# Two attention layers in split precision: the low parts of the q and k weights subtracted ahead of the softmax mask

## What was changed

In ten slots the four low parts of a weight block (`split_pair`) are subtracted at the begin of VectorE's slot, ahead of `shift_scores`, in place of behind `normalise`. The values are the same. The fourth block of layer 1's plain weights (`LAST_PLAIN`) stays in its place, and the block of `LOW_AT_ONCE` too.

```diff
@@ -1215,6 +1215,9 @@
                 r = round_of(k, p)
                 within, _ = v_tiles(k, p)
                 seven = r is not None and not plain(k + 1)
+                in_front = divmod(pair - 1, PAIRS)
+                if in_front in LATE and in_front not in LOW_AT_ONCE:
+                    split_pair(*LATE[in_front])
                 shift_scores(pair)
                 if (k, p) == (STAGES, 1):
                     for half in range(2):
@@ -1223,9 +1226,6 @@
                     add_side(r)
                 if pair >= 2:
                     normalise(pair - 2)
-                in_front = divmod(pair - 1, PAIRS)
-                if in_front in LATE and in_front not in LOW_AT_ONCE:
-                    split_pair(*LATE[in_front])
                 if in_front == LAST_PLAIN[0]:
                     split_pair(*LAST_PLAIN[1])
                 if (k, p) in DVE_SUMS_WITHIN:
```

## What the kernel has to compute

```python
qkv = (x @ Wqkv + bqkv).reshape(b, n, 3, h, dh)
scores = jnp.einsum('bhnd,bhmd->bhnm', q, k) * scale
scores = jnp.where(mask[None, None], scores, jnp.finfo(scores.dtype).min)
attn = jax.nn.softmax(scores, axis=-1)
y = jnp.einsum('bhnm,bhmd->bhnd', attn, v)
y = jnp.transpose(y, (0, 2, 1, 3)).reshape(b, n, e)
...
x = _layernorm(x + (y @ Wproj + bproj), axis=-1)      # twice, each with weights of its own
```

## Baseline

| | |
|---|---|
| time, median of 3 | 1785.18 us |
| the profiled execution | 1786.05 us, its span 1784.3 us |
| TensorE matmul busy | 1760.6 us, 99% |
| VectorE busy | 1478.8 us, 83% |
| ScalarE busy | 889.0 us, 50% |
| GpSimd busy | 822.2 us, 46% |
| granted TensorE clock | 0.996 of full |

### Profiler output for the unedited kernel

One profiled execution on the slowest core, in us unless ns is written; L12 is line 12 of the kernel. 1 busy time (PEld: TensorE's weight loads), 2 busy tenths in 40 slices (PEclk: granted clock), 3 DMA queues, 4 the chain that ended last, 5 costly groups with the idle time before them and its releaser, 6 DMA issues.

```text
span 1784.3 us, 58491 instructions
## 1 busy us (share of the span) xinstructions
PE 1760.6 (99%) x25664; PEld 1503.3 (84%) x25664; DVE 1478.8 (83%) x1973; ACT 889.0 (50%) x1689; POOL 822.2 (46%) x768
## 2 busy tenths in 40 slices
PE   9999999999999999999999999999999999999997
PEld 8788888888888888888778788888888888888885
DVE  5788988888888888888868988888888888888887
ACT  5455544554554455545445455555455544544533
POOL 1455544545544555542325454554445554445511
PEclk9999999999999999999999999999999999999999
DMA  9123222222212222123323122212222212222111
GB/s 220 42 61 90 61 61 67 64 70 61 51 53 67 61 73 61 42 62 91 96 72 96 50 61 73 61 44 60 67 61 67 62 37 66 71 63 61 43 49 43
DMA packets 124524, 118.63 MB, mean 66 GB/s; under 512 B 8816, under 2 KB 88688, under 8 KB 124272
## 3 DMA queue, kind: packets, MB, share of 16 engines
q1 hardware_dynamic: 123632, 113.85, 25.8%
q10 hardware_dynamic: 640, 1.05, 0.3%
HBM read 81.31 MB, written 33.55 MB: 64 GB/s over the span
## 4 chain that ended last, share of the span: by engine, by line
PE 93%; DVE 4%; issue 1%; ACT 1%; POOL 0%; POOLq 0%; DVEq 0%
PE acc L559 32%; PE acc L615 18%; PE acc L701 13%; PE acc L706 7%; PE att L660 6%; PE att L647 6%; PE att L677 5%; PE acc L588 5%; DVE wqk_lo L1059 1%; PE att L615 1%; PE acc L718 1%; DVE row_max L1102 0%; ACT probsT L928 0%; DVE probs L1096 0%; DVE x_res L1130 0%
## 5 line engine op out<-in xcount | busy, mean ns | idle before, releaser
L559 PE MATMUL acc<-x_hi,wqk_hi 128*128 128x256 f32 x1568 | 473.9, 302 | 6.3 <-DVE qk L1089 5.5
L559 PE MATMUL acc<-x_lo,wqk_hi 128*128 128x256 f32 x1568 | 443.1, 283 | 0.0
L559 PE MATMUL acc<-x_hi,wqk_lo 128*128 128x256 f32 x1568 | 441.2, 281 | 0.0
L1297 POOL TENSOR_TENSOR var_eps<-mean_var,epsilon 128x1 f32<-128x1 f32 x128 | 24.2, 189 | 844.2 <-DVE mean_var L1136 844.2
L909 ACT ACTIVATE partial<-acc,bias_qkv 128x256 f32<-128x256 f32 x336 | 159.0, 473 | 493.4 <-PE acc L559 493.4
L559 PEld LDWEIGHTS acc<-x_hi,wqk_hi 128*128 128x128 f32 x1568 | 296.2, 189 | 25.4 <-DVE wqk_lo L1059 6.1
L559 PEld LDWEIGHTS acc<-x_lo,wqk_hi 128*128 128x128 f32 x1568 | 295.1, 188 | 0.2 <-issue 0.2
L559 PEld LDWEIGHTS acc<-x_hi,wqk_lo 128*128 128x128 f32 x1568 | 295.1, 188 | 0.0
L928 ACT ACTIVATE probsT<-att 128x1024 f32<-128x1024 f32 x123 | 126.5, 1029 | 220.4 <-PE att L660 220.4
L1104 DVE TENSOR_TENSOR probs<-probs,row_max 128x1024 f32<-128x1024 f32 x128 | 206.1, 1610 | 4.4
L1110 DVE TENSOR_REDUCE row_sum<-probs 128x16 f32<-128x1024 f32 x128 | 156.0, 1219 | 61.7 <-ACT probs L934 61.4
(11 more groups left out here) (105 smaller groups left out, 3349.2 us busy)
## 6 DMA issues: line engine op xcount, KB each, us to landing
x_res<-in_x SPq DMA_DIRECT2D x64, 256.0 KB, 2.9
hidden<-x_res SPq DMA_DIRECT2D x64, 256.0 KB, 2.1
x_in<-hidden SPq DMA_DIRECT2D x64, 256.0 KB, 5.1
x_res<-hidden SPq DMA_DIRECT2D x64, 256.0 KB, 2.7
out<-x_res SPq DMA_DIRECT2D x64, 256.0 KB, 2.1
x_in<-in_x SPq DMA_DIRECT2D x60, 256.0 KB, 5.4
w_raw<-in_L_gnn_Wqkv SPq DMA_DIRECT2D x96, 64.0 KB, 2.1
w_raw<-in_L_gnn_Wqkv SPq DMA_DIRECT2D x16, 128.0 KB, 6.3
```

The source lines that it names most:

```text
L559: last = nc.tensor.matmul(bank, w[:, e, kk, P * j:P * (j + 1)], xs[:, e, kk, :], start=(e in (A11, A12, S3) and kk == 0 and i == 0), stop= ...
```

## Forecast, written ahead of the run

TensorE was taken to bound the kernel, busy 99% of the span. Gains of 1.7 + 1.9 = 3.6 us, less 0.3 us for mask waits, gave 3.3 us net and 1781.9 us, between 1780.0 and 1784.6.

## On the chip

Run time stayed within half a per cent, down by 0.37%.

The changed kernel took 1777.93 us (median of 6, 1776.5 to 1778.82) against 1784.22 us of the kernel before (median of 6, 1783.41 to 1786.08): 6.3 us less, ratio 0.9963 with a 95% interval of 0.9950 to 0.9976.

What follows compares the result with a forecast made beforehand.

Steps and rivals of the forecast that it cites:

- TensorE bounds the kernel, and its waits for that addition go: TensorE, busy 99% of the span, waits for the addition at L1089 three times, 5.5 us in all; 3.6 us gained.
- Contention with GpSimd stretches the subtractions: Slot near 130 us: four low parts take 1.50 + 2.17 us beside GpSimd's burst, 1.43 us where it is quiet.
- Each of the two long waits gives back only a part, 1.7 of 2.05 us and 1.9 of 2.6: Waits for L1089: 1.7 of 2.05 us gained near 130 us, 1.9 of the longest, 2.6 us, of the same pattern.
- some 0.5 comes back when a later subtraction meets GpSimd: Slot near 130 us: of 2.2 us saved on the low parts, some 0.5 is lost again to GpSimd later.
- 0.3 us off for waits on a late mask: Mask 1.43 us later, ending 131.84 against transposes from 132.33; 0.3 us taken off the 3.6 us for such waits.
- Nothing from the slot near 977 us: Third wait, 0.8 us: low parts put first meet GpSimd's 6.03 us of x_lo from 973.15, so no gain expected.
- No term for any other slot: Of the ten slots changed, the sum counts gains only at the listed waits for L1089: 1.7 + 1.9 = 3.6 us.
- A wait costs its own length: Gains are priced from the idle time of TensorE's waits for L1089, 5.5 us in all, the longest 2.6 us.

## Review

### Why the prediction was wrong in size

The main cause of the measured gain: the kernel before let VectorE's four weight subtractions run beside GpSimd's token sums, which stretched them from 1.4 to 3.7 us. The addition behind them, which frees a bank for TensorE, came late, and TensorE lost 2.05 and 2.63 us of waiting in two slots. With the subtractions first in the slot they take 1.5 us, and both slots last 13.50 us, where they lasted 15.79 and 19.13. A second part is the clock: behind the longer wait TensorE's granted clock stood at half for most of the next 6.5 us, which cost 3.0 us more in the profiled execution, but by subtraction only about 0.6 us of the difference of the medians.

- *TensorE bounds the kernel, and its waits for that addition go: right.* They vanished in all three places, from 5.5 us to none. With the subtractions moved in the last slot alone the kernel was 4.2 us faster, with them moved in the nine others 3.6 us.
- *Contention with GpSimd stretches the subtractions: right.* With GpSimd's sums cut to 8 of 256 columns beside those two slots and the order left as it was, both long waits went and the time fell by 6.7 us. The Trainium skill (SBUF — State Buffer, "Who interferes with whom") says that a VectorE instruction with two SBUF inputs contends with GpSimd's reads, that reductions never do, and that issue order decides who is blocked. The traces agree: the 256 column subtraction took 0.42 or 1.50 us; the row maximum took 1.22 us even where it ran wholly beside a sum of GpSimd's; the subtraction of the row maximum took 2.09 us when it began 0.3 us into a sum, and 1.23 us when it began as one ended, and the next sum, begun 0.08 us later, took 2.31 us.
- *Each of the two long waits gives back only a part, 1.7 of 2.05 us and 1.9 of 2.6, since "some 0.5 comes back when a later subtraction meets GpSimd": wrong.* Nothing came back. In the slot near 130 us the subtraction of the row maximum got shorter by 0.86 us, and the addition came 3.0 us earlier, more than the wait was long. The first slot became 2.29 us shorter, the second lost its whole 2.63 us wait.
- *0.3 us off for waits on a late mask: wrong.* In the two slots of the long waits the mask was on time. The only wait for it came in the slot near 977 us, for which the prediction had put nothing.
- *Nothing from the slot near 977 us: right.* The moved subtractions met GpSimd's low parts of the tokens there and took 1.05 + 2.18 us, and a wait of 0.84 us for the addition was exchanged for one of 0.82 for the mask; the slot went from 14.57 to 14.53 us.
- *No term for any other slot: a small miss.* The slots near 72 and 990 us became 0.36 us shorter each. VectorE had been some tenths of a microsecond late there, too little to stand in the list of waits.
- *A wait costs its own length: wrong where the clock falls.* The prediction has no term for the clock. The slot of the longest wait, put at 1.9 us, became 5.6 us shorter in the profiled executions. The half clock stands in the trace of the kernel before (0.53 over the 6.5 us behind the wait), but not in its list of waits, and its mean over the whole program, 0.996, looks harmless. With seven products of no use put into each of the two long waits, and the addition as late as ever, the kernel was 3.2 us faster (1.4 to 4.6). So in that session, on another chip, the clock at these waits cost about 3 us at the median.

The sum of what was measured: 0.36 + 2.29 + 0.04 + 0.36 + 2.63 = 5.7 us of waits, where 3.3 was forecast. To the 6.3 us between the medians 0.6 are missing, and these are put down to the clock; they were not measured in those same executions. Of the 3.0 us by which the forecast was short, 1.6 are thus the three amounts taken off without need (0.6, 0.7 and 0.3), 0.8 the small slots and 0.6 the clock. Why the clock fell at a wait of 2.05 us in one execution and not in another was not tried and stays open.

### What to carry to other kernels

Price a wait of the bounding engine by the length of its stage beside an undisturbed stage of the same kind (19.1 against 13.5 us here), not by the idle time in the list of waits (2.6 us); look at the granted clock right behind it. Do so in more than one execution where that can be had: the same wait cost the clock in some and not in others. When two engines stretch each other's work, first try to move the short work to where the other engine is quiet. Taking it out of the way of the addition waited for, still stretched, gave 3.7 us; putting it where it is short gave 6.3, each against the kernel before in its own session. Where such a wait can't be removed, work of no use in it can pay, as it did here by 3.2 us.

### What the hardware showed that was not expected

- Waits of TensorE of 2.05 to 2.63 us were enough for the granted clock to go from full to half, for 3 to 6.5 us of matmuls, at a price of 1.4 to 3.0 us. At the same wait of 2.05 us it stayed at full in another execution. Behind waits of 1.13 and 1.7 us, with the subtractions put behind the addition, it stayed at 1.00.
- Near the end of the program TensorE has waits of 1.2 and 0.7 us, 1.5 us apart, before and after the change alike. Behind them the clock fell to half for 3.4 us in the profiled execution before, and not in the one after. So the idleness alone did not settle it.
- Seven products of 512 columns in the wait, 1.79 us of work, kept it at full with 0.47 and 1.02 us of idleness left.
- GpSimd and VectorE stretch each other, and which of them is late turns on less than 0.1 us: VectorE's subtraction of the row maximum began 0.08 us ahead of a sum of GpSimd's and was short, the sum long. Begun 0.3 us into the sum before it, it had been the long one. Even a sum of 8 columns took 1.29 us in place of 0.21 when it began 0.02 us behind that subtraction. So an earlier start can shorten instructions that nobody moved.
